# Four raw-weight places for two, and the side work around the pair steps rearranged

## The edit

The ring of raw weights gets two more places in memory that is unused at that time (`up_sum` and `csp1`), and the third load is issued before batch 2's transposed input. Signs of units 0 to 2 are taken during the attention stage, later ones two steps ahead instead of three; the comparisons are spread over steps 1 to 8. Batch 1's sums of rows and weights, batch 2's statistics and norms move to earlier single steps; batch 3's norms, sums and both additions of batch 1's output move to later pairs. The single steps use PSUM banks 1 and 3 for gate and up instead of 0 and 1, and a pair's products wait one by one for the addition that frees their bank. The four output scalings stand one place earlier among a pair's additions.

```diff
-RAW = 2
+RAW = 4
-AHEAD = 3
+AHEAD = 2
+GATE_BANK, UP_BANK = 1, 3
+        wraw2 = nc.alloc_sbuf_tensor_at("wraw2", [P, UW], f32, offset=csp1_at)
+        raw_weights = [wraw[:, 0, :], wraw[:, 1, :], up_sum[:, :, :, :].rearrange("p j x c -> p (j x c)"), wraw2[:, :]]
 ...
             def load_weights(u):
+                if u == RAW - 1:
+                    sp.wait_ge(proj_done, 2 * B)
                 if u >= RAW:
                     sp.wait_ge(w_checked, u - RAW + 1)
 ...
             load_x(3)
+            load_weights(2)
             load_xt(2)
             load_xt(3)
             turn_rows(0)
-            for u in range(2, NU):
+            for u in range(3, NU):
 ...
             def pair(n, p):
-                if p > 0:
+                if single_before:
+                    pe.wait_ge(hidden_ready, n)
+                else:
                     pe.wait_ge(up_right_kept, p)
                 product(n, 3, block_weight, 1, B21).then_inc(p2_done, 1)
 ...
-                if pair_of(n - 1) is None:
-                    pe.wait_ge(silu_done, n)
-                    pe.wait_ge(hidden_ready, n)
-                else:
+                if p > 0:
                     pe.wait_ge(up_left_kept, p)
-                    pe.wait_ge(u5_kept, p)
                 product(n, 0, sum_weight, 1, T2).then_inc(p6_done, 1)
                 down(n - 3, 2)
+                if single_before:
+                    pe.wait_ge(silu_done, n)
+                else:
+                    pe.wait_ge(u5_kept, p)
                 product(n, 1, sum_weight, 0, T1).then_inc(p5_done, 1)
 ...
# ScalarE
-                if b == 2:
-                    weights_hi(0)
+                if b > 0:
+                    weights_hi(b - 1)
 ...
-            weights_hi(1)
+            weights_hi(2)
 ...
-            weights_hi(2)
-            act.wait_ge(mix_done, B * T)
-            weights_hi(3)
 ...
-                if n in (NU + 2, NU + 3):
-                    norm(2, (2 * (n - NU - 2), 2 * (n - NU - 2) + 1))
+                if n in (NU, NU + 1):
+                    norm(2, (2 * (n - NU), 2 * (n - NU) + 1))
 ...
# VectorE
-            weights_check(1)
             hidden_lo(0)
 ...
-            weights_check(2)
-            weights_check(3)
 ...
                     gate_left(n, p)
+                    if second:
+                        scale_out(b - 1, 0)
                     u2(p)
                     if second:
-                        scale_out(b - 1, 0)
+                        scale_out(b - 1, 1)
                     u5(p)
                     if second:
-                        scale_out(b - 1, 1)
+                        scale_out(b - 1, 2)
                     gate_right(p)
                     if second:
-                        scale_out(b - 1, 2)
+                        scale_out(b - 1, 3)
                     up_right(n, p)
-                    if second:
-                        scale_out(b - 1, 3)
 ...
-                if n + AHEAD < NU:
-                    weights_check(n + AHEAD)
+                if n < 6:
+                    weights_check(n)
+                if n in (4, 5):
+                    row_stats2(2, (2 * n - 8, 2 * n - 7))
+                if n == 6:
+                    weights_check(6)
+                    weights_check(7)
+                if n == 8:
+                    weights_check(9)
+                    weights_check(10)
+                if n == 9:
                     row_sums(1)
+                if n == 10:
+                    weight_sums(0, (1, 3, 2, 4))
 ...
                 if n == NU + 1:
-                    row_stats2(2)
-                    variance2(2)
+                    row_sums_lo(1, 0)
+                    row_sums_lo(1, 1)
                 if n == NU + 2:
                     weight_sums(1, (1, 3))
-                    shift2(2)
+                if n == NU + 3:
                     weight_sums(1, (2, 4))
-                if n == NU + 3:
+                if n == 2 * NU - 1:
+                    shift2(3)
                     weight_sums(2, (1, 3, 2, 4))
-                    row_stats2(3, (0, 1))
```

More of the change, by code:

```diff
@@ L65, in flamingo_kernel @@
         wraw_at = nc.sbuf_base
-        wraw = sb("wraw", [P, RAW, UW])
+        wraw = sb("wraw", [P, 2, UW])
         wqs = sb("wqs", [P, 2, 2, CT, P], f32r)
@@ L238, in load_weights @@
             def load_weights(u):
+                if u == RAW - 1:
+                    sp.wait_ge(proj_done, 2 * B)
                 if u >= RAW:
                     sp.wait_ge(w_checked, u - RAW + 1)
-                sp.dma_start(wraw[:, u % RAW, :], wu[u]).then_inc(w_in[u % RAW], DMA)
+                sp.dma_start(raw_weights[u % RAW], wu[u]).then_inc(w_in[u % RAW], DMA)
             def load_xt(b):
@@ L420, in gate_up @@
                     if pair_before is not None:
-                        pe.wait_ge((up_left_kept, u5_kept)[m], pair_before + 1)
+                        pe.wait_ge((u5_kept, up_right_kept)[m], pair_before + 1)
                     elif n > 0:
@@ L426, in gate_up @@
                             rows = rows16[b][:, ap, 2 * (k // 2):2 * (k // 2) + 2, :, k % 2, :]
-                            last = MM(sc[:, m, :], gate_up_weight(i, m, k), rows.rearrange("p e t l -> p (e t) l"),
+                            last = MM(sc[:, (GATE_BANK, UP_BANK)[m], :], gate_up_weight(i, m, k), rows.rearrange("p e t l -> p (e t) l"),
                                       start=(k == 0 and ap == HI), stop=(k == T - 1 and ap == LO))
@@ L442, in pair @@
                 pe.wait_ge(rows_in, (b + 1) * TURN)
+                single_before = pair_of(n - 1) is None
                 if p > 0:
@@ L617, in weights_hi @@
                 act.wait_ge(w_in[u % RAW], (u // RAW + 1) * DMA)
-                A(W16[:, u, :], wraw[:, u % RAW, :], ACT.Sign).then_inc(w_hi, 1)
+                A(W16[:, u, :], raw_weights[u % RAW], ACT.Sign).then_inc(w_hi, 1)
             def norm(b, tiles=range(T)):
@@ L708, in silu @@
                     act.wait_ge(hidden_ready, n - 1)
-                A(silu_out[:, n % 2, :], sc[:, GATE, :], ACT.Silu, scale=usc[:, GATE, n % NU:n % NU + 1]).then_inc(silu_done, 1)
+                A(silu_out[:, n % 2, :], sc[:, GATE_BANK, :], ACT.Silu, scale=usc[:, GATE, n % NU:n % NU + 1]).then_inc(silu_done, 1)
             def keep_p1(p):
@@ L746, in _ @@
                     if n == NU + 8:
+                        shift(1, 0)
+                        shift(1, 1)
+                    if n == 2 * NU:
                         norm(3, (0, 1, 2))
-                    if n == 2 * NU:
+                    if n == 2 * NU + 2:
+                        norm(3, (3,))
                         norm_hi(3, 0)
                         norm_hi(3, 1)
-                    if n == 2 * NU + 2:
+                    if n == 2 * NU + 4:
                         row_sums_hi(3, 0)
                         row_sums_hi(3, 1)
-                    if b > 1 and i in (4, 6):
-                        shift(b, i - 4)
-                        shift(b, i - 3)
+                    if b > 1 and i in (6, 8):
+                        shift(b, i - 6)
+                        shift(b, i - 5)
                     silu_pair(n, p)
@@ L766, in _ @@
                     norm_hi(1, n - 1)
[L767 to L770, removed]
+                if 5 <= n < 5 + T:
+                    shift(0, n - 5)
+                if n == NU - 1:
+                    row_sums_hi(1, 0)
+                    row_sums_hi(1, 1)
                 if n in (NU, NU + 1):
-                    shift(1, 2 * (n - NU))
-                    shift(1, 2 * (n - NU) + 1)
-                if n in (NU + 2, NU + 3):
-                    norm(2, (2 * (n - NU - 2), 2 * (n - NU - 2) + 1))
+                    norm(2, (2 * (n - NU), 2 * (n - NU) + 1))
                 if n == 2 * NU - 1:
-                    norm(3, (3,))
+                    shift(1, 2)
+                    shift(1, 3)
             def general():
@@ L916, in weights_check @@
                 dve.wait_ge(w_hi, u + 1)
-                raw = wraw[:, u % RAW, :]
+                raw = raw_weights[u % RAW]
                 V.scalar_tensor_tensor(out=raw, in0=raw, scalar=1.0, in1=W16[:, u, :],
@@ L1005, in hidden @@
                     dve.wait_ge(hid_lo, n - 1)
-                V.scalar_tensor_tensor(out=hid[:, n % 2, :], in0=sc[:, UP, :], scalar=usc[:, UP, n % NU:n % NU + 1],
+                V.scalar_tensor_tensor(out=hid[:, n % 2, :], in0=sc[:, UP_BANK, :], scalar=usc[:, UP, n % NU:n % NU + 1],
                                        in1=silu_out[:, n % 2, :], op0=ALU.mult, op1=ALU.mult).then_inc(hidden_ready, 1)
@@ L1097, in _ @@
                     hidden_lo(n + 1)
-                    if n == NU + 4:
-                        row_stats2(3, (2, 3))
+                    if n in (NU + 4, NU + 6):
+                        row_stats2(3, (n - NU - 4, n - NU - 3))
+                    if n == NU + 8:
                         variance2(3)
-                    if n == NU + 6:
-                        shift2(3)
```

(35 more changed lines are left out.)

## The computation

```python
x = x + tanh(g_xattn[0]) * xattn(layernorm(x), ctx_1024, Wq, bq, Wk, bk)
x = x + tanh(g_ffn[0]) * ffn(layernorm(x), gate_w, up_w, down_w, gate_s, up_s, down_s)

def xattn(logits, features, Wq, bq, Wk, bk):
    query, key = features @ Wq.T + bq, features @ Wk.T + bk
    attention = softmax(query @ key.T)            # [b, n, m]
    return einsum('bln,bmn->blm', logits, attention)

def ffn(x, gate_w, up_w, down_w, gate_s, up_s, down_s):   # weights are -1, 0 or 1
    g, u = (x @ gate_w.T) * gate_s, (x @ up_w.T) * up_s
    return ((silu(g) * u) @ down_w.T) * down_s
```

## Where the time went without the edit

| what | value |
|---|---|
| median of 3 runs | 310.8 us (310.5 to 311.55) |
| profiled execution | 310.39 us, span 308.6 us |
| TensorE busy | 297.2 us (96%) |
| VectorE busy | 238.6 us (77%) |
| ScalarE busy | 160.1 us (52%) |
| GpSimd busy | 78.8 us (26%) |

### Profiler output for the unedited kernel

The page is one execution under the profiler, slowest core; times in us unless marked ns, Lnnn a source line. Parts: engine busy times, 40 slices in busy tenths (PEclk is TensorE's granted clock), DMA queues, the critical chain, the costliest instruction groups (busy, mean ns, idle before and its releaser), DMA issues.

```text
span 308.6 us, 4636 instructions
## 1 busy us (share of the span) xinstructions
PE 297.2 (96%) x1746; PEld 197.6 (64%) x1746; DVE 238.6 (77%) x391; ACT 160.1 (52%) x243; POOL 78.8 (26%) x65
## 2 busy tenths in 40 slices
PE   7999999999989999999979999999999999999992
PEld 6788888877734444444457665776776577777641
DVE  3889788978968775886979995698877569878764
ACT  4797568895656556464284366263531323353220
POOL 1355624353000000005206650653350000420020
PEclk9999999999999999999999999999999999999998
DMA  7913950560454593024303172317330000030004
GB/s 277 427 48 136 419 196 0 151 121 2 143 213 157 182 215 146 2 41 95 138 3 66 29 141 40 68 34 104 68 138 0 2 0 3 0 138 1 0 2 142
DMA packets 34634, 31.56 MB, mean 102 GB/s; under 512 B 30256, under 2 KB 30512, under 8 KB 33200
## 3 DMA queue, kind: packets, MB, share of 16 engines
q1 hardware_dynamic: 34320, 30.69, 33.8%
q10 hardware_dynamic: 288, 0.52, 0.5%
HBM read 19.67 MB, written 4.19 MB: 77 GB/s over the span
## 4 chain that ended last, share of the span: by engine, by line
PE 77%; DVE 12%; issue 4%; DMA 3%; ACT 3%; POOL 0%; SPq 0%; DVEq 0%; ACTq 0%
PE sc L435 21%; PE slot L475 20%; PE sc L427 16%; PE slot L409 11%; PE slot L386 2%; DVE st L860 2%; DMA craw<-ctxT 2%; DVE xraw L1064 1%; DMA wraw<-wu 1%; PE slot L364 1%; PE sc L380 1%; PE sc L382 1%; PE sc L381 1%; DVE hid L1011 1%; DVE work L1006 1%
## 5 line engine op out<-in xcount | busy, mean ns | idle before, releaser
L475 PE MATMUL slot<-W,hid 128*128 128x512 f16 x346 | 92.5, 379 | 0.4 <-DVE xraw L1064 0.4
L427 PE MATMUL sc<-rows,W 128*128 128x512 f16 x288 | 65.2, 379 | 1.0 <-ACT craw L709 0.8
L727 ACT ACTIVATE hid<-work 128x512 f16<-128x512 f32 x44 | 27.7, 629 | 60.1 <-DVE work L1006 32.1
L435 PE MATMUL sc<-rows,W_sums 128*128 128x256 f16 x416 | 53.9, 273 | 2.1 <-DVE work L1006 1.2
L435 PEld LDWEIGHTS sc<-rows,W_sums 128*128 128x128 f16 x416 | 40.5, 98 | 18.6 <-DVE craw L1021 1.9
L427 PEld LDWEIGHTS sc<-rows,W 128*128 128x128 f16 x288 | 27.5, 98 | 36.5 <-issue 2.2
L475 PEld LDWEIGHTS slot<-W,hid 128*128 128x128 f16 x346 | 33.6, 98 | 22.1 <-DVE xraw L1064 1.3
L409 PE MATMUL slot<-mixT,xs 128*128 128x512 f32 x192 | 45.0, 392 | 0.0
L1257 POOL TENSOR_TENSOR xraw<-X,xraw 128x512 f32<-128x512 f32 x13 | 16.1, 1272 | 109.7 <-DVE xraw L1064 65.2
L1011 DVE TENSOR_TENSOR hid<-work,hid 128x512 f16<-128x512 f32 x44 | 31.1, 715 | 12.3 <-ACT hid L727 11.8
L435 PE MATMUL sc<-rows,W 128*128 128x256 f16 x312 | 40.4, 273 | 0.0
(11 more groups left out here) (113 smaller groups left out, 356.6 us busy)
## 6 DMA issues: line engine op xcount, KB each, us to landing
wraw<-wu SPq DMA_DIRECT2D x11, 768.0 KB, 4.6
xraw<-xT SPq DMA_DIRECT2D x4, 1024.0 KB, 5.2
X<-x SPq DMA_DIRECT2D x4, 1024.0 KB, 10.1
out<-xraw SPq DMA_DIRECT2D x3, 1024.0 KB, 3.9
craw<-ctxT SPq DMA_DIRECT2D x3, 512.0 KB, 5.7
out<-xraw SPq DMA_DIRECT2D x3, 256.0 KB, 2.6
craw<-ctxT ACTq DMA_DIRECT2D x2, 256.0 KB, 3.7
rows<-pieces SPq DMA_TRANSPOSE x28, 3.2
```

Source lines behind the costliest of these rows:

```text
L427: last = MM(sc[:, m, :], gate_up_weight(i, m, k), rows.rearrange("p e t l -> p (e t) l"), start=(k == 0 and ap == HI), stop=(k == T - 1 an ...
L435: last = MM(sc[:, bank, j * H:(j + 1) * H], weight(n + j, which, k), rows_block(n // NU, ap, slice(blk, blk + 1))[:, 0, :, k, :], start=(j ...
L475: return MM(slot[:, t, :], hid16[:, hp, n % T, t * P:(t + 1) * P], down_weight(n), start=(n % NU == 0 and hp == HI), stop=(stop and hp == LO))
L727: A(hid16[:, HI, n % T, :], hid[:, n % 2, :], ACT.Copy).then_inc(hid_hi, 1)
```

## Timing with the edit

| | before | after |
|---|---|---|
| median | 311.02 us (310.5 to 311.55, 4 runs) | 306.15 us (305.17 to 306.5, 4 runs) |
| profiled execution, span | 310.39 us, 308.6 us | 306.5 us, 304.8 us |

What follows compares the result with a forecast made beforehand. TensorE was taken to bound the kernel, busy 297.2 of 308.6 us. The terms 0.84 + 2.08 - 0.3 + 0.36 gave 3.0 us, plus 0.6 us; 310.8 - 3.6 gave 307.2 us, range 305.6 to 309.4 us.

Steps and rivals of the forecast that it cites:

- TensorE bounds the kernel, and only its stops can be won: Whole kernel: TensorE busy 297.2 us of a 308.6 us span; no matmul goes away, so only its idle places can be won.
- First stop: Start of batch 0's feed-forward: ScalarE's sign of the fourth weight unit waits for its load; TensorE's 0.84 us idle should go.
- Second stop: Batch 1's first pairs: TensorE waits 1.15, 0.47 and 0.46 us for VectorE's statistics and weight sums, 2.08 us together.
- 0.3 us that stay: Batch 1's first pairs: the part of the 2.08 us wait expected to remain after the change.
- Each product waiting only for its own bank: Batch 1's first pairs: each product waits only for the addition freeing its bank; part of the 2.08 us, no own size.
- Third stop: Pair with the tile scalings, batches 2 and 3: scalings one addition earlier end before the down product, winning 0.36 us together.
- The surcharge of 0.6 us for pipelined ends: At the stops: each costs more than its idle column, as the pipelined end before it is lost; 0.6 us added.
- The way to the slower side: Third raw load and unit 0's sign delay ScalarE's norms; batches 2 and 3 mix 2 us late each; 312 us, slower 0.04.

## Review

### Why the prediction was right

The main cause of the 4.87 us is that sums and statistics on VectorE and batch 2's norms on ScalarE moved away from the last single steps and the first pairs of batch 1, where they stood in front of results that the pairs wait for. This is 2.59 us of the 5.47 us by which TensorE's feed-forward stretches shrank. The pairs took 31.48 us before and 28.70 us after the change; with only the order of banks and waits put back they took 28.89 us, so 2.59 us of the 2.78 us come from those moves. By the starts of the products 1.32 us of this are the stop at the first pair's third product, which goes back to batch 2's statistics and norms, and 1.27 us the two stops at the sixth products of the first two pairs. The other way round, with all those steps and the banks and waits put back in the changed kernel, the pairs took 31.84 us and the kernel 309.53 us against 306.15 us.

- **TensorE bounds the kernel, and only its stops can be won: right.** It was busy for 297.2 us before and 296.4 us after. The five feed-forward stretches lost 5.47 us in length, and in each of them TensorE is now busy from end to end.
- **First stop, the signs of the weights waiting for their load: right in mechanism, sized at 0.84 us, measured 1.27 us.** The kernel before with only the four places for raw weights and their order of loads shortened that stretch from 16.82 to 15.55 us, as much as the whole change gains there, and took 309.57 us.
- **Second stop, batch 1's first pairs: right in place, sized at 2.08 us less 0.3 us that stay, measured 2.78 us, and nothing stayed.** The prediction put all three waits down to VectorE's statistics and weight sums. For the waits of 0.47 and 0.46 us the trace bears this out: in the first pair weight sums and batch 3's statistics fill VectorE (3.24 of 3.27 us) up to the addition that TensorE waits for, in the second pair statistics alone stand there. The late hidden product in front of them has its part, and no run separates the two. For the first and longest wait, 1.15 us, a link was missed, which runs over ScalarE. Two norms stood in its order in front of the last single step's SiLU and waited 2.04 us for the shift made of late statistics; in the changed kernel with batch 2's statistics and norms put back VectorE then idled 2.16 us for that SiLU, and TensorE 2.37 us for the hidden product. In the kernel before the norms waited 2.04 us too, and the hidden product came 3.03 us behind the first pair's start in both. Where the second half of the second group of weight sums and the third group stood made no difference to it; the first half of the second group stands right in front of the shift in all these kernels and was not tested. Batch 1's row sums and first weight sums went back together with the statistics and have no run of their own; in the kernel before VectorE was done with them and idled 0.65 us in front of the hidden product at 144.75 us, ahead of the statistics. The Trainium skill (PSUM — Partial Sum Buffer, "Engine vs sequencer instructions") calls the queues of ScalarE and VectorE strict FIFO. The trace agrees: with the statistics put back the SiLU began at 155.47 us, 0.10 us before the end of the norms that began at 154.05 us and took 1.52 us.
- **Each product waiting only for its own bank: right, but small, and no term of the sum stood for batches 2 and 3.** Put back, it cost 0.19, 0.20 and 0.19 us in batches 1, 2 and 3. Kept while the sums and statistics were late, it moved the wait from the third product (1.16 us) to the second (2.37 us), and in the traced execution, where the clock fell behind that stop, the pairs took 32.92 us instead of 31.84 us.
- **Third stop, the output scalings: right in mechanism, sized at 0.36 us, measured 0.71 us.** One place later they cost 0.35 us in batch 2 and 0.36 us in batch 3.
- **The surcharge of 0.6 us for pipelined ends: the right reason, and the term that was too small.** The six idle entries add up to 3.28 us, and between starts each cost 0.16 to 0.17 us more, whatever its length: 0.18 us became 0.35 us, 0.47 us 0.64 us, 1.15 us 1.32 us, and the 2.37 us of the kernel with the statistics put back 2.54 us. This is as much as the rows of neighbouring matmuls overlap (16 of them take 3.62 us, and what follows starts after 3.45 or 3.46 us). Six times that is 1.0 us. The other 1.2 us of the 5.47 us lay where the prediction had no idle entry: 0.26 us in the first single steps, 0.32 us in the single steps ahead of the pairs, 0.58 us at the three single steps behind a pair, which the banks won. The 0.3 us that were to stay did not.
- **The way to the slower side came, at a sixth of its price, and once.** The prediction put 2 us each on the mixing of batches 2 and 3. Batch 2's waited 0.30 us, which cost 0.32 us, and batch 3's not at all. The third load ahead of batch 2's input was no part of it: with only the four raw places and their order of loads the way to the second single step took 72.25 us, as before (72.28 us), and 72.56 to 72.64 us wherever the sign of unit 0 stands in batch 1's attention. ScalarE's idle time took up the rest.

So 5.47 us won less 0.32 us lost is 5.15 us by the traces, against 4.87 us by the medians. The two spans differ by only 3.8 us, since the execution after lost 1.10 us at the opening and 0.25 us behind the last stretch; over the eight traces the opening takes 10.45 to 11.55 us and the rest 16.34 to 16.85 us. The 306.15 us lie in the predicted 305.6 to 309.4 us, nearer its low end, since the stops were sized too low and nothing of the second stayed.

### What to carry to other kernels

Size a stop by the distance between the starts of two steps, set against the same steps where nothing waits: here every idle entry fell short of it by the same 0.16 to 0.17 us, half the cost of a short stop and little of a long one, and 1.2 us had no entry at all. When a busy engine seems to be late, look whether it idles itself in front of the late instruction: here VectorE waited for ScalarE, which waited for VectorE, and moving the early producer was what counted. An order of buffers that asks for a result one product earlier moves the wait as well: look for when that result comes.

### What the runs showed of the hardware

A stop of 2.37 us was followed by a lower clock of TensorE. In the changed kernel with batch 2's statistics and norms put back the granted clock was 1.00 through the stop and 0.50 from 158 to 161 us, the lower of its two levels (1.2 and 2.4 GHz), and back at 1.00 from 162 us; 1.68 us were lost after the stop. With a stop of 1.16 us one product later, in the kernel with the banks and waits put back as well, the clock stayed at 1.00. The Trainium skill (TensorE: Matmul & The Clock Gate, "What's actually happening") names the same two levels for an idle and a busy TensorE; the trace agrees with the levels by 0.50 and 1.00, but here 0.50 was granted when TensorE was at work again.

The clock does not fall in every execution. Two kernels had the stop of 2.37 us, this one and the one with the remaining sums put back too, and each trace shows the fall. Of their twenty timed runs nine have a mean granted clock of 0.988 to 0.993 and took 310.38 to 311.15 us, both traced ones among them; the other eleven have 0.994 to 0.999 and took 307.71 to 310.26 us. No run of another kernel here is under 0.994. That the fall is what sets the nine apart is inferred, since none of the eleven has a trace. It means that the medians of these two kernels, 310.32 and 309.32 us, mix two kinds of executions, so their difference is not read as a gain. The ten runs of the kernel with the stop of 1.16 us spread from 309.29 to 310.36 us, so where the clock held, the new order of banks seems to cost nothing even with late statistics.
